# A recommender tower with pairwise feature products: all seven chunks of layer 1 in full precision, and another order of ScalarE's copies

## The chip, the core and the metric

One core of a Trainium2 chip runs the kernel. The metric is the device time of the whole launch in microseconds (us), lower is better.

## What is computed

For each of 1024 rows of a batch, 39 embeddings of 16 numbers are looked up in 39 tables (`ids` gives the rows). They go through two layers that multiply fields with each other and mix the products, then through a small dense network (512, 256, 1). The layers, cut to what matters:

```python
Xi = inputs                                   # (1024, 39, 16)
for W in (W0, W1):                            # (39*39, 128), (39*128, 128)
    z = jnp.einsum('bmd,bnd->bdmn', X0, Xi)
    z = z.reshape(z.shape[0], z.shape[1], M0 * mi)
    Xi = jnp.einsum('bdp,po->bod', z, W)
    res.append(Xi)
z = jnp.sum(jnp.concatenate(res, axis=1), axis=-1)      # (1024, 256)
h = jnp.maximum(jnp.concatenate([z, dense_ctx], 1) @ W_top1 + b_top1, 0)
h = jnp.maximum(h @ W_top2 + b_top2, 0)
y = h @ W_top3                                          # (1024, 1)
```

All is float32.

## The kernel before, in words

The batch goes through in 32 steps of 32 rows; a step has 32 x 16 = 512 columns (`COLS`). Four steps make a group (128 rows).

**Data.** GpSimd gathers the rows of the tables with indirect DMAs: 9 calls a step into `emb` (L288), of which 6 buffers exist, and 3 more a group into `extra` (L279). SyncE's queue does the rest in order. In each step it waits for the gathers, writes the rows to a scratch area in HBM (`write`, L206 and L208; `write_extra`, L199, once a group), waits until they have landed, and loads them back (`load`) in two arrangements: `first` (L224), 126 partitions with each field three times, and `z` (L226) in four pieces, 126 partitions by 7 chunks, shifted so that chunk by chunk all pairs of fields meet. `PIECES` are the chunks (0), (1, 2), (3, 4), (5, 6). `first` and `z` have three buffers; a load waits until the products of three steps earlier are done.

**Layer 1.** ScalarE copies `first` into PSUM (`copy_first`, L443). VectorE multiplies each piece of `z` by it in place (`multiply_fields`, L549). TensorE multiplies the seven chunks by the weights and adds them up in one PSUM bank (`layer1`). The first three pieces (five chunks) are split: ScalarE rounds the piece to float32r into `high` (`round_high`, L450), VectorE puts the rest into `low` (`take_low`, L558), and TensorE makes three products a chunk (L306 to L308). The weights are split the same way once, at the start (`ws_h`, `ws_l`). The last piece (chunks 5 and 6) is a plain float32 product (L310), which the profile shows as two matmuls a chunk.

**Behind it.** The sum of layer 1 is copied out by ScalarE (`copy_x1`, L456), transposed on TensorE (`turn_x1`, L317) and copied again (`copy_x1t`, L462). `first` itself is transposed too (`turn_x`, L326) and spread by VectorE (`spread_x`, L565). `multiply_layers` (L342) multiplies the two on TensorE in two halves of a step, and ScalarE copies the products of each half into `prod` (`copy_prod`, L471). TensorE makes one half only when ScalarE has copied the half before it.

**Fill.** Between the pieces of layer 1 TensorE has three places, `fill(s, 0)` to `fill(s, 2)`. In them it does layer 2 (L356) of an older group: 4, 5 and 4 fields in three of four steps, none in a step whose number divides by 4. In the steps from 12, 20 and 28 on it also does blocks of the dense network (`top_layers`) of two groups: four blocks L375/L379, two blocks L384, one block L388. ScalarE ends each block (`end_top`: L489, L492, L494), and TensorE begins the next one only then. `TOP_BLOCKS` says how many in each of four steps; block i of a step goes to place i. The last two groups of the dense network and the last group of layer 2 come after the loop.

**The order.** Each engine's order is written out. In step s TensorE does piece 0, turn_x1(s-1), fill 0, piece 1, half 0 of multiply_layers(s-1), fill 1, piece 2, half 1, turn_x(s), fill 2, piece 3. ScalarE's loop (L509) is:

```python
                if s:
                    copy_x1(s - 1)
                    copy_x1t(s - 1)
                if s + 1 < STEPS:
                    copy_first(s + 1)
                    round_high(s + 1, 0)
                    round_high(s + 1, 1)
                end_fill(s, 0)
                if s:
                    copy_prod(s - 1, 0)
                if s + 1 < STEPS:
                    round_high(s + 1, 2)
                end_fill(s, 1)
                if s:
                    copy_prod(s - 1, 1)
                end_fill(s, 2)
```

VectorE does in a step: multiply 0, multiply 1, low 0, multiply 2, low 1, multiply 3, low 2, spread_x(s-1). L80, L269 and L606 are waits and stores around the program.

Of the kernel before, what the change touches and what calls it, by code (L numbers as in the profile page):

```python
# [8 lines left out]
F32R = mybir.dt.float32r  # L9
BF16 = mybir.dt.bfloat16  # L10
# [43 lines left out]
SPLIT = 3  # L54
SPLIT_CHUNKS = sum(len(p) for p in PIECES[:SPLIT])
# [14 lines left out]
TOP_BLOCKS = (3, 2, 1, 1)  # L70
# [8 lines left out]
def build(nc, ids, tables, dense, w0a, w0b, w1, wt1, wt1d, wt2, wt3, b1, b2, eye_d, own_d, x_d, out):  # L79
    with ExitStack() as ctx:  # L80
# [16 lines left out]
        ws_h = sb("ws_h", [P, CHUNKS, NO], F32R)  # L97
        ws_l = sb("ws_l", [P, CHUNKS, NO], F32R)
# [11 lines left out]
        high = sb("high", [P, 2, SPLIT_CHUNKS, COLS], F32R)  # L110
        low = sb("low", [P, SPLIT_CHUNKS, COLS], F32R)
# [44 lines left out]
        split_high = sem("split_high")  # L156
        split_low = sem("split_low")
# [136 lines left out]
        def _(pe):  # L294
            def layer1(s, piece):
                out_ps = x1_ps[s % 2]
                if piece == 0 and s >= 2:
                    pe.wait_ge(x1t_ready, s - 1)
                if piece < SPLIT:
                    pe.wait_ge(split_low, SPLIT * s + piece + 1)  # L300
                else:
                    pe.wait_ge(made, NP * s + piece + 1)
                for c in PIECES[piece]:
                    start, stop = c == 0, c == CHUNKS - 1
# [87 lines left out]
            def fill(s, i):  # L392
# [5 lines left out]
                if i < len(blocks):  # L398
                    top_layers(u, blocks[i])
# [4 lines left out]
            pe.wait_ge(ws_ready, 3)  # L404
            for s in range(STEPS):
                layer1(s, 0)
                if s:
                    turn_x1(s - 1)
                fill(s, 0)
# [3 lines left out]
                fill(s, 1)  # L413
# [3 lines left out]
                turn_x(s)  # L417
                fill(s, 2)
                layer1(s, 3)
# [18 lines left out]
        def _(act):  # L438
# [5 lines left out]

            def round_high(s, piece):
                act.wait_ge(made, NP * s + piece + 1)
                if s >= 2:
                    act.wait_ge(used, NP * (s - 2) + piece + 1)
                at = chunks_of(piece)
                nc.scalar.copy(high[0:K, s % 2, at, :], z[0:K, s % ZS, at, :]).then_inc(split_high, 1)  # L450
# [46 lines left out]
            def end_fill(s, i):  # L497
                u, blocks = top_blocks_in(s)
                if i < len(blocks):
                    end_top(u, blocks[i])  # L500
# [3 lines left out]
            act.wait_ge(ws_ready, 1)  # L504
            nc.scalar.copy(ws_h[:, :, :], ws_a[:, :, :]).then_inc(ws_ready, 1)
            copy_first(0)
            for piece in range(SPLIT):
                round_high(0, piece)
            for s in range(STEPS):  # L509
                if s:  # L510
                    copy_x1(s - 1)
                    copy_x1t(s - 1)
                if s + 1 < STEPS:
                    copy_first(s + 1)
                    round_high(s + 1, 0)
                    round_high(s + 1, 1)
                end_fill(s, 0)
                if s:
                    copy_prod(s - 1, 0)
                if s + 1 < STEPS:  # L520
                    round_high(s + 1, 2)
                end_fill(s, 1)
# [138 lines left out]
```

## Time and profile before

| | |
|---|---|
| Median of 3 runs | 506.72 us (505.92 to 506.86) |
| Time of the profiled execution | 507.27 us |
| Its span, first to last instruction | 505.4 us |
| Mean granted TensorE clock | 0.929 |
| TensorE matmuls busy | 427.3 us (85%) |
| VectorE busy | 254.9 us (50%) |
| ScalarE busy | 199.4 us (39%) |
| GpSimd busy | 335.5 us (66%) |
| DMA, mean rate | 155 GB/s, 78.29 MB |

Busy shares are averages over the whole span. A matmul is shown from its start to its modelled end, so that neighbours overlap: what one takes of TensorE is read from the start of one to the start of the next. A timeline merges neighbouring instructions of the same kind ("x4"). "idle before <-" is the time in which an engine had nothing to run ahead of an instruction, and what ended it. The transfers of a DMA are not in the timeline; SPq rows are their issues.

### The profile page before, as it was taken

The numbers are of one execution on the slowest core, as the hardware profiler recorded it, in microseconds if no ns is written. First come the engines' busy times: TensorE is split into PE (matmuls) and PEld (weight loads), VectorE is DVE, ScalarE is ACT, GpSimd is POOL, SyncE is SP. The second block draws the span as 40 slices with busy tenths as digits, with TensorE's granted clock in tenths as the row PEclk, the third lists the DMA queues.
The fourth block names the chain that finished last, engine by engine and source line by source line (L and its number), as shares of the span: only waits on it lengthen the run. The fifth ranks groups of instructions, "written<-read, shape, count | busy, mean of one in ns | idle before, by whom it ended". The sixth has DMA issues, their size and how long they took to land.

```text
span 505.4 us, 6598 instructions
## 1 busy us (share of the span) xinstructions
PE 427.3 (85%) x2412; PEld 312.3 (62%) x2412; DVE 254.9 (50%) x263; ACT 199.4 (39%) x309; POOL 335.5 (66%) x316
## 2 busy tenths in 40 slices
PE   7945476548898889899999888699999786999997
PEld 7933354336675557567776656477767663677695
DVE  2052455535556565655666656646667545356000
ACT  1021243333444444444455444344455344244322
POOL 6777777777777777777778777777777777200000
PEclk9977777788799889999999999899999899899999
DMA  3187677876656665666566666656665666550000
GB/s 99 33 212 195 175 187 173 198 186 185 176 162 179 177 189 155 202 182 181 162 181 174 185 164 177 183 169 163 185 183 152 165 180 179 177 164 1 1 1 0
DMA packets 51802, 78.29 MB, mean 155 GB/s; under 512 B 13141, under 2 KB 31066, under 8 KB 51770
## 3 DMA queue, kind: packets, MB, share of 16 engines
q1 hardware_dynamic: 41786, 75.29, 50.8%
q0 software_dynamic: 9984, 2.58, 5.8%
q8 instruction: 19, 0.31, 0.3%
q14 instruction: 13, 0.11, 0.1%
HBM read 73.49 MB, written 4.35 MB: 154 GB/s over the span
## 4 chain that ended last, share of the span: by engine, by line
POOL 29%; DMA 27%; SPq 18%; PE 15%; issue 10%; ACT 0%; DVE 0%; POOLq 0%
POOL emb L288 26%; DMA rows<-emb 21%; SPq L226 9%; PE l_ps L356 4%; DMA emb<-in_tables,rows_at 3%; POOL extra L279 3%; SPq L224 3%; SPq L199 3%; SPq L206 2%; DMA z<-rows 2%; PE x_ps L310 1%; PE prod_ps L342 1%; PE mlp_ps L379 1%; PE mlp_ps L384 1%; PE x_ps L306 1%
## 5 line engine op out<-in xcount | busy, mean ns | idle before, releaser
L288 POOL DMA_INDIRECT emb<-in_tables,rows_at x288 | 309.1, 1073 | 87.7 <-issue 86.5
L549 DVE TENSOR_TENSOR z<-z,first_ps 126x1024 f32<-126x1024 f32 (+1 forms) x128 | 138.0, 1085 | 188.9 <-DMA z<-rows 133.5
L450 ACT CAST high<-z 126x1024 fp32r<-126x1024 f32 (+1 forms) x96 | 86.8, 905 | 118.9 <-DVE z L549 115.0
L558 DVE TENSOR_TENSOR low<-z,high 126x1024 fp32r<-126x1024 f32 (+1 forms) x96 | 100.1, 1043 | 12.9 <-PE x_ps L308 12.8
L306 PE MATMUL x_ps<-high,ws_h 126*128 126x512 f32 x160 | 86.7, 542 | 11.9 <-DVE low L558 11.9
L342 PE MATMUL prod_ps<-xb,x1t 64*128 64x160 f32 x512 | 55.7, 339 | 48.3 <-ACT prod L471 48.3
L356 PE MATMUL l_ps<-prod,w_sb 128*128 128x128 f32 x624 | 85.0, 284 | 0.0
L342 PEld LDWEIGHTS prod_ps<-xb,x1t 64*128 64x128 f32 x512 | 39.3, 198 | 72.9 <-ACT prod L471 55.7
L356 PEld LDWEIGHTS l_ps<-prod,w_sb 128*128 128x128 f32 x624 | 77.1, 196 | 3.6 <-issue 3.6
L310 PE MATMUL x_ps<-z,ws_a 126*128 126x512 f32 x128 | 67.6, 655 | 0.0
L307 PE MATMUL x_ps<-high,ws_l 126*128 126x512 f32 x160 | 65.9, 412 | 0.0
L308 PE MATMUL x_ps<-low,ws_h 126*128 126x512 f32 x160 | 65.8, 411 | 0.0
L471 ACT COPY prod<-prod_ps 128x640 f32<-128x640 f32 x64 | 44.0, 688 | 27.4 <-PE prod_ps L342 27.4
L306 PEld LDWEIGHTS x_ps<-high,ws_h 126*128 126x128 f32 x160 | 32.1, 201 | 27.7 <-issue 15.5
L456 ACT COPY x<-x_ps 128x512 f32<-128x512 f32 x32 | 18.8, 587 | 60.3 <-PE x_ps L310 60.3
L307 PEld LDWEIGHTS x_ps<-high,ws_l 126*128 126x128 f32 x160 | 32.1, 200 | 11.6 <-issue 7.7
L310 PEld LDWEIGHTS x_ps<-z,ws_a 126*128 126x128 f32 x128 | 25.3, 218 | 18.8 <-issue 18.7
L308 PEld LDWEIGHTS x_ps<-low,ws_h 126*128 126x128 f32 x160 | 31.6, 198 | 7.8
L443 ACT COPY first_ps<-first 126x512 f32<-126x512 f32 x32 | 19.0, 594 | 35.2 <-DMA first<-rows 35.2
L279 POOL DMA_INDIRECT extra<-in_tables,rows_at x24 | 26.2, 1091 | 9.6 <-issue 7.0
L565 DVE TENSOR_TENSOR xb<-x_ps,own 128x624 f32<-128x624 f32 x32 | 25.7, 802 | 11.8 <-PE x_ps L326 11.4
L462 ACT COPY x1t<-x_ps 128x512 f32<-128x512 f32 x32 | 18.8, 586 | 23.7 <-PE x_ps L317 23.6
(38 smaller groups left out, 233.4 us busy)
## 6 DMA issues: line engine op xcount, KB each, us to landing
z<-rows SPq DMA_DIRECT2D x96, 504.0 KB
first<-rows SPq DMA_DIRECT2D x32, 252.0 KB
z<-rows SPq DMA_DIRECT2D x32, 252.0 KB
emb<-in_tables,rows_at POOLq DMA_INDIRECT x288
rows<-emb SPq DMA_DIRECT2D x32, 72.0 KB
w_sb<-in_w SPq DMA_DIRECT2D x3, 640.0 KB, 10.5
rows<-emb SPq DMA_DIRECT2D x32, 54.0 KB
weights<-in_wt SPq DMA_DIRECT2D x2, 512.0 KB
```

The source lines that it names most:

```text
L226: sp.dma_start(z[0:K, s % ZS, chunks_of(piece), :].rearrange("p c e -> p (c e)"), rows_of(s, CHUNKS, chunks[0], len(chunks))).then_inc(loa ...
L288: pool.indirect_dma_start(emb[:, s % EMBS, j, :], None, tables, bass.IndirectOffsetOnAxis(ap=rows_at[:, g, at:at + 1].bitcast(U32), axis=0 ...
L306: nc.tensor.matmul(out_ps[:, :], ws_h[0:K, c, :], high[0:K, s % 2, c, :], start=start, stop=False)
L307: nc.tensor.matmul(out_ps[:, :], ws_l[0:K, c, :], high[0:K, s % 2, c, :], start=False, stop=False)
L308: last = nc.tensor.matmul(out_ps[:, :], ws_h[0:K, c, :], low[0:K, c, :], start=False, stop=stop)
L310: last = nc.tensor.matmul(out_ps[:, :], ws_a[0:K, c, :], z[0:K, s % ZS, c, :], start=start, stop=stop)
L342: last = nc.tensor.matmul(prod_ps[:, q, i * OWNERS * NM:(i + 1) * OWNERS * NM], x1t[r, s % 2, g, :], xb[r, s % 2, g, :, :].rearrange("p b ...
L356: last = nc.tensor.matmul(l2_ps[:, 0:GB], w1_sb[:, m, :], prod[:, g % 2, m, :], start=m == 0, stop=m == NF - 1)
L450: nc.scalar.copy(high[0:K, s % 2, at, :], z[0:K, s % ZS, at, :]).then_inc(split_high, 1)
L471: nc.scalar.copy(prod[:, g % 2, :, b:b + STEP // 2].rearrange("p m (q b) -> p m q b", q=STRIPS), prod_ps[:, :, 0:2 * OWNERS * NM].rearrang ...
L549: nc.vector.tensor_tensor(z[0:K, s % ZS, at, :], z[0:K, s % ZS, at, :], first_ps[0:K, :].unsqueeze(1).broadcast_to([K, n, COLS]), ALU.mult ...
L558: nc.vector.tensor_tensor(low[0:K, at, :], z[0:K, s % ZS, at, :], high[0:K, s % 2, at, :], ALU.subtract).then_inc(split_low, 1)
```

## The change

All seven chunks are multiplied as plain float32, so `high`, `low`, `ws_h`, `ws_l` and their casts and subtractions go. The orders of TensorE, ScalarE and VectorE are written anew: TensorE does turn_x ahead of turn_x1, and the fill places come one later in the step, behind both halves of `multiply_layers` and behind piece 3. ScalarE does all copies of step s-1 first, and `copy_first(s + 1)` last. Blocks of the dense network go to places 0 and 2, two in a step. VectorE does spread_x(s) behind its four multiplies.

```diff
-SPLIT = 3
-SPLIT_CHUNKS = sum(len(p) for p in PIECES[:SPLIT])
-TOP_BLOCKS = (3, 2, 1, 1)
+TOP_BLOCKS = (2, 2, 2, 1)
+TOP_PLACES = (0, 2)
...
             def layer1(s, piece):
-                if piece < SPLIT:
-                    pe.wait_ge(split_low, SPLIT * s + piece + 1)
-                else:
-                    pe.wait_ge(made, NP * s + piece + 1)
+                pe.wait_ge(made, NP * s + piece + 1)
                 for c in PIECES[piece]:
-                    if piece < SPLIT:
-                        nc.tensor.matmul(out_ps[:, :], ws_h[0:K, c, :], high[0:K, s % 2, c, :], start=start, stop=False)
-                        nc.tensor.matmul(out_ps[:, :], ws_l[0:K, c, :], high[0:K, s % 2, c, :], start=False, stop=False)
-                        last = nc.tensor.matmul(out_ps[:, :], ws_h[0:K, c, :], low[0:K, c, :], start=False, stop=stop)
-                    else:
-                        last = nc.tensor.matmul(out_ps[:, :], ws_a[0:K, c, :], z[0:K, s % ZS, c, :],
-                                                start=start, stop=stop)
+                    last = nc.tensor.matmul(out_ps[:, :], ws_a[0:K, c, :], z[0:K, s % ZS, c, :],
+                                            start=c == 0, stop=c == CHUNKS - 1)
...
                 u, blocks = top_blocks_in(s)
-                if i < len(blocks):
-                    top_layers(u, blocks[i])
+                if i in TOP_PLACES[:len(blocks)]:
+                    top_layers(u, blocks[TOP_PLACES.index(i)])
...
             for s in range(STEPS):
                 layer1(s, 0)
+                turn_x(s)
                 if s:
                     turn_x1(s - 1)
-                fill(s, 0)
                 layer1(s, 1)
                 if s:
                     multiply_layers(s - 1, 0)
-                fill(s, 1)
+                fill(s, 0)
                 layer1(s, 2)
                 if s:
                     multiply_layers(s - 1, 1)
-                turn_x(s)
+                fill(s, 1)
+                layer1(s, 3)
                 fill(s, 2)
-                layer1(s, 3)
...
-            def round_high(s, piece):
...
             for s in range(STEPS):
                 if s:
                     copy_x1(s - 1)
+                    end_fill(s - 1, 2)
                     copy_x1t(s - 1)
+                    copy_prod(s - 1, 0)
+                end_fill(s, 0)
+                if s:
+                    copy_prod(s - 1, 1)
+                end_fill(s, 1)
                 if s + 1 < STEPS:
                     copy_first(s + 1)
-                    round_high(s + 1, 0)
-                    round_high(s + 1, 1)
-                end_fill(s, 0)
-                if s:
-                    copy_prod(s - 1, 0)
-                if s + 1 < STEPS:
-                    round_high(s + 1, 2)
-                end_fill(s, 1)
-                if s:
-                    copy_prod(s - 1, 1)
-                end_fill(s, 2)
...
-            def take_low(s, piece):
...
-            for s in range(STEPS + 1):
-                if s < STEPS:
-                    multiply_fields(s, 0)
-                    multiply_fields(s, 1)
-                    take_low(s, 0)
-                    multiply_fields(s, 2)
-                    take_low(s, 1)
-                    multiply_fields(s, 3)
-                    take_low(s, 2)
-                if s:
-                    spread_x(s - 1)
+            for s in range(STEPS):
+                for piece in range(NP):
+                    multiply_fields(s, piece)
+                spread_x(s)
```

## Rows read from the trace of the kernel before

**Rows 1.** the waits: engine, line, waited for: us in total, times, longest us

```profile
POOL emb L288 <- issue: 86.5, 284, 0.3
...
PE prod_ps L342 <- ACT prod L471: 48.3, 16, 7.5
...
POOL emb L288 <- DMA rows<-emb: 1.2, 4, 0.3
```

**Rows 2.** the DMA queue's own waits (SyncE), same columns

```profile
SPq L224 <- DMA rows<-emb: 136.8, 32, 8.0
```

**Rows 3.** groups by line, shapes apart: busy us, mean ns, idle before, releasers

```profile
L288 POOL DMA_INDIRECT emb<-in_tables,rows_at x288 | 309.1, 1073 | 87.7 <-issue 86.5 <-DMA rows<-emb 1.2
```

**Rows 4.** timeline, VectorE and GpSimd: start us, duration us, engine, line, operation

```profile
292.57 1.22 DVE L549 TENSOR_TENSOR z<-z,first_ps 126x1024 f32<-126x1024 f32 x1 [2.13 <-DMA z<-rows]
...
293.24 0.94 POOL L288 DMA_INDIRECT emb<-in_tables,rows_at  x1 [0.30 <-issue]
...
298.42 1.22 DVE L558 TENSOR_TENSOR low<-z,high 126x1024 fp32r<-126x1024 f32 x1
298.49 1.96 POOL L288 DMA_INDIRECT emb<-in_tables,rows_at  x1 [0.30 <-issue]
```

**Rows 5.** timeline of SyncE's issues of `first`, steps 20, 21, 22, 24, 28, 31

```profile
298.17 0.82 SPq L224 DMA_DIRECT2D first<-rows  x1
...
310.81 0.82 SPq L224 DMA_DIRECT2D first<-rows  x1
...
323.16 0.82 SPq L224 DMA_DIRECT2D first<-rows  x1
...
349.92 0.82 SPq L224 DMA_DIRECT2D first<-rows  x1
...
404.23 0.82 SPq L224 DMA_DIRECT2D first<-rows  x1
...
441.95 0.82 SPq L224 DMA_DIRECT2D first<-rows  x1
```

**Rows 6.** timeline, all engines, 417 to 429 us, around step 28

```profile
417.12 0.82 SPq L224 DMA_DIRECT2D first<-rows  x1
...
425.51 1.22 DVE L549 TENSOR_TENSOR z<-z,first_ps 126x1024 f32<-126x1024 f32 x1 [2.79 <-DMA z<-rows]
...
426.77 1.04 ACT L450 CAST high<-z 126x1024 fp32r<-126x1024 f32 x1 [3.40 <-DVE z L549]
...
427.72 0.47 ACT L489 ACTIVATE h<-mlp_ps,b_sb 128x256 f32<-128x256 f32 x1
...
428.24 1.22 PE L375 MATMUL mlp_ps<-dense_sb,weights 16*128 16x256 f32 x2 [4.39 <-ACT h L489]
```

**Rows 7.** timeline of TensorE, steps 29 to 31

```profile
441.02 0.69 PE L375 MATMUL mlp_ps<-dense_sb,weights 16*128 16x256 f32 x2
...
442.42 0.58 PE L306 MATMUL x_ps<-high,ws_h 126*128 126x512 f32 x1
...
451.43 1.88 PE L310 MATMUL x_ps<-z,ws_a 126*128 126x512 f32 x4
...
453.38 0.39 PE L307 MATMUL x_ps<-high,ws_l 126*128 126x512 f32 x1
453.61 0.40 PE L308 MATMUL x_ps<-low,ws_h 126*128 126x512 f32 x1
453.99 0.66 PE L317 MATMUL x_ps<-eye,x 128*128 128x128 f32 x4
454.48 1.06 PE L356 MATMUL l_ps<-prod,w_sb 128*128 128x128 f32 x8
...
476.34 1.88 PE L310 MATMUL x_ps<-z,ws_a 126*128 126x512 f32 x4
```

**Rows 8.** the chain that ended last, in order of time: start, us, what

```profile
42.52 8.96 DMA emb<-in_tables,rows_at
```

**Rows 9.** busy us (count) by stretch, then granted clock, DMA share, GB per s

```profile
427.00:433.00 6.00, 4.76 (x11) 3.37 (x12) 3.83 (x4) 3.20 (x5) 4.78 (x5) 0.53 0.37 97
```

More of the change, by code:

```diff
@@ L8 @@
 F32 = mybir.dt.float32
-F32R = mybir.dt.float32r
-BF16 = mybir.dt.bfloat16
 I32 = mybir.dt.int32
@@ L443, in copy_first @@
                 nc.scalar.copy(first_ps[0:K, :], first[0:K, s % ZS, :]).then_inc(first_ready, 1)
-            def round_high(s, piece):
[L446 to L450, printed above, removed]
             def copy_x1(s):
@@ L498, in end_fill @@
                 u, blocks = top_blocks_in(s)
-                if i < len(blocks):
-                    end_top(u, blocks[i])
+                if i in TOP_PLACES[:len(blocks)]:
+                    end_top(u, blocks[TOP_PLACES.index(i)])
                 if i == len(L2_FIELDS) - 1 and layer2_in(s) is not None and s % GROUP == GROUP - 1:
                     copy_outs(layer2_in(s))
-            act.wait_ge(ws_ready, 1)
-            nc.scalar.copy(ws_h[:, :, :], ws_a[:, :, :]).then_inc(ws_ready, 1)
             copy_first(0)
-            for piece in range(SPLIT):
-                round_high(0, piece)
             for s in range(STEPS):
@@ L511, in _ @@
                     copy_x1(s - 1)
+                    end_fill(s - 1, 2)
                     copy_x1t(s - 1)
+                    copy_prod(s - 1, 0)
[3 more added lines that the diff above has]
+                end_fill(s, 1)
                 if s + 1 < STEPS:
                     copy_first(s + 1)
-                    round_high(s + 1, 0)
-                    round_high(s + 1, 1)
-                end_fill(s, 0)
-                if s:
-                    copy_prod(s - 1, 0)
-                if s + 1 < STEPS:
-                    round_high(s + 1, 2)
-                end_fill(s, 1)
-                if s:
-                    copy_prod(s - 1, 1)
-                end_fill(s, 2)
             end = STEPS - 1
             copy_x1(end)
+            end_fill(end, 2)
             end_top(3, 0)
@@ L551, in multiply_fields @@
                                         ALU.mult).then_inc(made, 1)
-            def take_low(s, piece):
-                at = chunks_of(piece)
-                dve.wait_ge(split_high, SPLIT * s + piece + 1)
-                if s:
-                    dve.wait_ge(used, NP * (s - 1) + piece + 1)
-                nc.vector.tensor_tensor(low[0:K, at, :], z[0:K, s % ZS, at, :], high[0:K, s % 2, at, :],
-                                        ALU.subtract).then_inc(split_low, 1)
             def spread_x(s):
@@ L586, in _ @@
             nc.vector.tensor_tensor(ws_a[:, :, :], ws_a[:, :, :], ws_b[:, :, :], ALU.add).then_inc(ws_ready, 1)
-            dve.wait_ge(ws_ready, 2)
-            nc.vector.tensor_tensor(ws_l[:, :, :], ws_a[:, :, :], ws_h[:, :, :], ALU.subtract).then_inc(ws_ready, 1)
-            for s in range(STEPS + 1):
-                if s < STEPS:
-                    multiply_fields(s, 0)
-                    multiply_fields(s, 1)
-                    take_low(s, 0)
-                    multiply_fields(s, 2)
-                    take_low(s, 1)
-                    multiply_fields(s, 3)
-                    take_low(s, 2)
-                if s:
-                    spread_x(s - 1)
+            for s in range(STEPS):
+                for piece in range(NP):
+                    multiply_fields(s, piece)
+                spread_x(s)
 def kernel(**inputs):
```

9 lines of the change are left out of this document (1 added, 8 removed).

## The prediction

> **What bounds the kernel now.** I read the waits first, then GpSimd's line, then the feed of data, then one late step in the timeline. Small differences count only from 0.2% (1.0 us), about what a measurement of this kernel can tell from none.
>
> The waits show two things [rows 1]. GpSimd hardly ever waits for a buffer (1.2 us); its other gaps are 0.3 us of issue, so it runs at its own pace for the whole feed. And TensorE loses 48.3 us before the multiplications of a finished step, waiting for ScalarE's copy of the products, although ScalarE is lightly used. SyncE's largest wait is for the landing of its own writes of rows, once in each step [rows 2].
>
> GpSimd's gathers take 1073 ns on average [rows 3], but most take 0.94. The timeline says why [rows 4]: a gather beside the multiply L549 (one operand in SBUF, one in PSUM) takes 0.94; a gather that starts within the subtraction L558 (both operands in SBUF) takes 1.96. I looked at all the long ones: nearly every one begins inside an L558 and ends some 0.8 us after it. The excess over 0.94 is 288 x 0.13 = 37 us on the embedding gathers alone.
>
> The feed is a loop on SyncE: write the rows of a step, wait until they have landed, issue five loads, next step. The issues of `first` mark it [rows 5]. Steps 20 to 24 take 51.75 us, a plain step (21 to 22) 12.35. There SyncE issues its next write as soon as its loads are out, so this is the loop's own pace, not GpSimd's. From 24 to 28 it needs 54.3 us, because by then GpSimd has used up its lead and SyncE waits for gathers.
>
> Around step 28 one sees the coupling [rows 6]. ScalarE must take up step 29 (cast L450 at 426.77) before it may end the top layer's block of step 28 (L489, 427.72), and TensorE, idle for 4.39 us, resumes at 428.24. All that time its own work of step 28 was ready; what it waited for is the next step's data, multiplied by L549 at 425.51. So TensorE runs most of a step behind its input: step 29's second piece is multiplied at 426.7 but used at 442.42 [rows 7].
>
> **The change, part by part.**
>
> Gathers. L558 vanishes, so each call should cost 0.94 + 0.30 us. On the path this counts at two places only. Up to 42.5 us the chain runs over GpSimd, and only then over landings [rows 8]. In that stretch I found four long gathers, 3.1 us in excess of 0.94, of which 0.6 lies beside the addition of ws_a and ws_b, which stays: 2.5 us gained, between 0 and 4. Between, the loop keeps its pace: nothing. From step 24 the loop keeps it too: to step 29 it takes 51.75 + 12.35 = 64.1 us in place of 417.12 - 349.92 = 67.2 [rows 5, 6]: 3.1 us. Together step 29's data come 5.6 us sooner, between 0 (the loop never profits) and some 8.
> The Trainium skill speaks against this part: its page "SBUF — State Buffer", section "Who interferes with whom", infers that a tensor_tensor with two SBUF inputs doesn't stall the generation of descriptors. By it the 5.6 would be 0. The two gathers in rows 4 say otherwise.
>
> Layer 1 in full precision. A split product comes every 0.235 us (453.38 to 453.61), three to a chunk: 0.70. L310's two full-precision chunks take from 451.43 to about 453.14 (L307 at 453.38 less the L306 before it): 1.71, or 0.853 a chunk [rows 7]. Five chunks in 32 steps make TensorE's work 160 x 0.15 = 24 us larger. Against it, a change of kind costs a gap: L308 should be through at 453.85, L317 starts at 453.99. With a like one on entry, some 0.26 us in each of three pieces, that gives back nearly all (0.78 of 0.76 a step). I take +0.3 a step, between 0 and 0.76.
> The page "FP8 and Floating Point Precision" of the Trainium skill, section "TensorE Precision Notes", has true fp32 make four passes. At 0.235 each that would be 0.94 a chunk and 0.6 us more in each step; the row's 0.853 is what I use.
>
> Casts and subtractions: gone from ScalarE and VectorE, where nothing behind them is late except the above. The splitting of the weights goes too; it ended at 11 us, long before the first product, so nothing.
>
> The order. ScalarE now does copy_x1, copy_x1t and both copies of products before copy_first of the next step. TensorE needs no data of step s+1 to end step s. This is the large term. What is late next is the input itself, or TensorE's own work. Behind copy_first, now last, only VectorE's multiply waits: copy of products 0.69, copy_first 0.59, L549 0.69, about 2.2 us with handovers. It is hidden by TensorE's fill 1, piece 3 and fill 2 (3.7 us); in one step of four, without layer 2, only by piece 3 (1.7), 0.5 us open, but there the data come later than that. So nothing, at most 0.5 in step 28. turn_x moves ahead, and VectorE's spread_x stands directly behind its four multiplies: its input is ready, nothing. SyncE's waits for free buffers end sooner, and its queue and GpSimd's keep their order: nothing else.
>
> The sum, along step 29. Its second piece is multiplied at 425.51 + 1.22 - 5.6 = 421.1. TensorE is there already: step 28's second piece comes a step sooner (12.9 us), and its work from there to step 29's is about 12. From here TensorE is the bound. Before, from piece 1 of step 29 to L310 of step 31 took 476.34 - 442.42 = 33.9 us [rows 7]. Added: two blocks of the top layers, which the old places had done before (441.02 to the first split product, about 1.6 each): +3.2. Already done: one transposition (453.99 to 454.48), -0.5. Form of the products: +0.8. That makes 37.4, so L310 of step 31 starts at 458.5 and ends at 460.2. Then come four fields of layer 2 that stood ahead of it (454.48's kind, 0.9), and the old tail, 505.4 - 478.05 = 27.35, +0.1 for a copy less covered. End: 488.55, 16.85 less than the span of 505.4. The profiled execution's time was 507.27, so 490.4. The median of the runs shown lies 0.55 lower: 489.9.
>
> **The rivals.**
>
> 1. The feed doesn't profit (the page's rule above; or gathers are freed but the loop's landings stay late). Then only the order counts, 5.6 us later: 495.5. For it: between steps 20 and 24 the loop is bound by landings, not gathers. Against: rows 4, and the slower stretch 24 to 28.
>
> 2. The feed gains more than I say, since calls that are never held up let each write start the moment it may. The limit is then TensorE: two late steps with a block each took 451.43 to 476.34, 12.45 each, about 11 without the block; steps 24 to 27, one of them without layer 2 (2.9 less), need some 41 us where the loop takes 51.75. Less 2 us of lag from the steps 20 to 23, that is up to 8 us: 482. Against: the loop is bound by landings.
>
> 3. The clock falls, and the kernel gets slower. From 427 to 433 us the granted clock was 0.53, mostly the 1.2 GHz level, right behind TensorE's 4.39 us without work [rows 9]. If TensorE, now ahead of its data, stood idle ahead of steps 28 to 31, its 67 us of work from there to the end would run partly at that level. It decides at 16.85 us of work at the lower level, a quarter of that stretch; with half of it the end is at 524. Against: from step 29 TensorE has no wait of over 0.5 us in my sum, and before it caught up at full clock from 433 on. A mild form (one fall of some 6 us of work at the lower level, as in rows 9) costs 3 us: 493.
> The Trainium skill's "TensorE: Matmul & The Clock Gate", section "Why this matters for your kernels", also warns that idle stretches between bursts of matmuls lower the clock. The trace agrees once, in rows 9.
>
> 4. The order doesn't detach TensorE, as copy_first at the end is on the path after all: the 2.2 us above in each of the last four steps, 8.8 us in all: 498.7.
>
> **How the numbers follow.** Forecast 0.55; the feed doesn't profit 0.18; it gains more 0.09; clock 0.11, of which 0.04 make it slower than before; order 0.04; something small that cancels all 0.03, a third of it within 0.2%, the rest slower. Range: from rival 2 (482) to rival 1 with 1.5 us for the form of the products on top, 497. That leaves out about 2 in 10: half of rival 2, rival 4, most of the clock's share. Faster 0.93, same 0.01, slower 0.06.
>
> **What would show it.** The mean of the gathers falls from 1073 ns to about 950, with long ones only beside L586. The wait of TensorE for the products' copy falls from 48.3 us to under 10. `first` of step 28 is issued near 399 instead of 404.23; its pace from 20 to 24 stays at 51 to 52. L310 of step 31 begins near 458 instead of 476.34. A full-precision chunk takes 0.853. The forecast is wrong if the waits for loads grow by as much as the others fall, if the feed's pace changes in either direction in the middle, or if the granted clock is below 0.95 behind 400 us.

## The result and the profile after

The changed kernel takes 489.77 us (median of 4 runs, 486.35 to 491.58), the one before 506.32 (4 runs, 503.32 to 506.86): a ratio of 0.968, 95% interval 0.960 to 0.975. The forecast was 489.9. The profiled execution took 488.1 us with a span of 486.3, 19.1 less than the span of before; in the forecast's own terms that is 2.3 less than its 488.55. So the total came out, but two of its terms did not, as the profile shows. An execution that took over 1.5% more than the fastest of its kernel counts as a slow one, and all ratios and medians below are of the others.

The page of the changed kernel, engines and granted clock in 40 slices:

```profile
PE 437.7 (90%) x2252; PEld 275.3 (57%) x2252; DVE 163.2 (34%) x166; ACT 117.8 (24%) x212; POOL 294.9 (61%) x316
...
PEclk9997887989999999999999999999999999999999
```

TensorE is busier (437.7 against 427.3 us) in a shorter span, and from the tenth slice on the granted clock is at nine tenths or more (1.00 from 150 to 480 us). The longest waits (columns as in rows 1):

```profile
DVE z L517 <- DMA z<-rows: 197.3, 94, 16.6
...
PE x_ps L293 <- DVE z L517: 41.4, 27, 5.9
```

The wait for ScalarE's copy of the products, 48.3 us before [rows 1], is gone from the list. What TensorE waits for now is its own input: L293, the full-precision product, for VectorE's multiply L517, 41.4 us. VectorE in turn waits for loads. SyncE's own waits:

```profile
SPq L216 <- DMA rows<-emb: 154.7, 32, 8.2
...
SPq L198 <- DMA emb<-in_tables,rows_at: 18.7, 3, 8.8
```

The landing of the written rows costs SyncE more than before (154.7 against 136.8 [rows 2]). It waits less for gathers, 18.7 us against 56.9, and stands the longer in its own loop. The row of before:

```profile
SPq L206 <- DMA emb<-in_tables,rows_at: 56.9, 12, 9.9
```

The gathers (columns as in rows 3):

```profile
L280 POOL DMA_INDIRECT emb<-in_tables,rows_at x288 | 271.9, 944 | 87.8 <-issue 86.3 <-DMA rows<-emb 1.5
```

944 ns against 1073 [rows 3]: nothing holds them up any more. The issues of `first`, steps 20, 24, 28 and 29:

```profile
294.54 0.82 SPq L216 DMA_DIRECT2D first<-rows  x1
...
346.82 0.82 SPq L216 DMA_DIRECT2D first<-rows  x1
...
396.23 0.82 SPq L216 DMA_DIRECT2D first<-rows  x1
...
408.09 0.82 SPq L216 DMA_DIRECT2D first<-rows  x1
```

Steps 20 to 24 take 52.3 us, as before (51.75 [rows 5]); steps 24 to 28 take 49.4, and before 54.3. Step 28's is issued at 396.2, where the forecast had it near 399; step 29's at 408.1, 9.0 us sooner than before where 5.6 were forecast. The timeline around step 28, all engines:

```profile
403.93 1.22 DVE L517 TENSOR_TENSOR z<-z,first_ps 126x1024 f32<-126x1024 f32 x1 [1.88 <-DMA z<-rows]
...
405.20 1.98 PE L293 MATMUL x_ps<-z,ws_a 126*128 126x512 f32 x4 [1.04 <-DVE z L517]
...
407.98 0.69 ACT L447 COPY prod<-prod_ps 128x640 f32<-128x640 f32 x1 [3.19 <-PE prod_ps L325]
...
412.72 0.59 ACT L426 COPY first_ps<-first 126x512 f32<-126x512 f32 x1
...
413.35 0.69 DVE L517 TENSOR_TENSOR z<-z,first_ps 126x512 f32<-126x512 f32 x1 [3.73 <-ACT first_ps L426]
```

Here the two kernels differ most. VectorE multiplies step 28's piece 1 at 403.93, and TensorE takes it at 405.20, 1.04 us after it ran out of work. ScalarE copies the products (L447 at 407.98) and only later takes up step 29 (L426 at 412.72). TensorE reaches piece 1 of step 29 at 417.25 (next fence). Before, that piece was multiplied at 425.5 and used at 442.4 [rows 6, 7]. From 405 on TensorE has no gap until the loop's end:

```profile
417.25 1.88 PE L293 MATMUL x_ps<-z,ws_a 126*128 126x512 f32 x4
419.06 0.81 PE L325 MATMUL prod_ps<-xb,x1t 64*128 64x160 f32 x8
...
420.89 0.69 PE L358 MATMUL mlp_ps<-dense_sb,weights 16*128 16x256 f32 x2
...
422.48 1.88 PE L293 MATMUL x_ps<-z,ws_a 126*128 126x512 f32 x4
...
426.26 1.88 PE L293 MATMUL x_ps<-z,ws_a 126*128 126x512 f32 x4
427.98 1.06 PE L339 MATMUL l_ps<-prod,w_sb 128*128 128x128 f32 x8
...
441.34 1.88 PE L293 MATMUL x_ps<-z,ws_a 126*128 126x512 f32 x4
...
455.88 1.88 PE L293 MATMUL x_ps<-z,ws_a 126*128 126x512 f32 x4
...
459.01 0.48 PE L358 MATMUL mlp_ps<-dense_sb,weights 16*128 16x128 f32 x2 [0.35 <-ACT outs L457]
```

(L293 products, L325 multiply_layers, L339 layer 2, L358 and L362 a block of the dense network.) From 417.25 to the start of step 31's last piece (455.88) it takes 38.6 us. Then come the four fields of layer 2 and a wait of 0.35 us for ScalarE's copy of `outs`.

### The profile page after: what moved, and what is told of

The parts are those of the page before. It is cut to its first block, busy times and chain, and to the rows that moved or that the text cites. A ratio compares the mean times of both kernels' runs of the same rounds, so it can differ in the third digit from the quotient of the medians.

```text
span 486.3 us, 5901 instructions
## 1 busy us (share of the span) xinstructions
PE 437.7 (90%) x2252; PEld 275.3 (57%) x2252; DVE 163.2 (34%) x166; ACT 117.8 (24%) x212; POOL 294.9 (61%) x316
## 4 chain that ended last, share of the span: by engine, by line
DMA 45%; SPq 28%; PE 16%; POOL 6%; issue 4%; ACT 0%; DVE 0%
DMA rows<-emb 38%; SPq L218 14%; POOL emb L280 5%; DMA z<-rows 5%; PE x_ps L293 5%; SPq L216 5%; SPq L198 4%; PE l_ps L339 4%; SPq L191 4%; PE prod_ps L325 2%; PE mlp_ps L362 1%; PE mlp_ps L367 1%; DMA emb<-in_tables,rows_at 1%; PE mlp_ps L358 1%; POOL extra L271 1%
## 5 line engine op out<-in xcount | busy, mean ns | idle before, releaser
L280 POOL DMA_INDIRECT emb<-in_tables,rows_at x288 | 271.9, 944 | 87.8 <-issue 86.3
L293 PE MATMUL x_ps<-z,ws_a 126*128 126x512 f32 x448 | 223.6, 616 | 41.7 <-DVE z L517 41.4
L517 DVE TENSOR_TENSOR z<-z,first_ps 126x1024 f32<-126x1024 f32 (+1 forms) x128 | 138.0, 1087 | 274.5 <-DMA z<-rows 197.3
L293 PEld LDWEIGHTS x_ps<-z,ws_a 126*128 126x128 f32 x448 | 77.8, 193 | 106.7 <-issue 79.2
L339 PEld LDWEIGHTS l_ps<-prod,w_sb 128*128 128x128 f32 x624 | 76.4, 191 | 17.2 <-issue 17.2
L339 PE MATMUL l_ps<-prod,w_sb 128*128 128x128 f32 x624 | 84.7, 282 | 0.0
L447 ACT COPY prod<-prod_ps 128x640 f32<-128x640 f32 x64 | 44.3, 692 | 150.6 <-PE prod_ps L325 142.8
L325 PEld LDWEIGHTS prod_ps<-xb,x1t 64*128 64x128 f32 x512 | 36.9, 187 | 48.0 <-issue 47.8
L325 PE MATMUL prod_ps<-xb,x1t 64*128 64x160 f32 x512 | 52.4, 323 | 0.0
L426 ACT COPY first_ps<-first 126x512 f32<-126x512 f32 x32 | 19.0, 593 | 57.5 <-DMA first<-rows 57.5
L309 PEld LDWEIGHTS x_ps<-eye,first 126*128 126x128 f32 x128 | 17.2, 150 | 18.8 <-issue 18.8
L386 PE MATMUL x_ps<-eye 128*128 128x128 f32 x192 | 24.7, 297 | 3.4 <-DMA own<-in_own 3.4
L432 ACT COPY x<-x_ps 128x512 f32<-128x512 f32 x32 | 18.7, 585 | 35.7 <-PE x_ps L293 35.7
L386 PEld LDWEIGHTS x_ps<-eye 128*128 128x128 f32 x192 | 24.5, 213 | 3.4 <-DMA own<-in_own 3.4
L300 PE MATMUL x_ps<-eye,x 128*128 128x128 f32 x128 | 21.1, 291 | 0.0
L309 PE MATMUL x_ps<-eye,first 126*128 126x126 f32 x128 | 20.7, 288 | 0.0
L300 PEld LDWEIGHTS x_ps<-eye,x 128*128 128x128 f32 x128 | 16.6, 152 | 0.0
L362 PE MATMUL mlp_ps<-outs,weights 128*128 128x256 f32 (+1 forms) x64 | 16.4, 379 | 0.0
```

What stands on the lines that cost most here:

```text
L280: pool.indirect_dma_start(emb[:, s % EMBS, j, :], None, tables, bass.IndirectOffsetOnAxis(ap=rows_at[:, g, at:at + 1].bitcast(U32), axis=0 ...
L300: last = nc.tensor.transpose(x1_ps[s % 2][:, g * P:(g + 1) * P], x1[:, s % 2, g * P:(g + 1) * P], eye[:, :])
L309: last = nc.tensor.transpose(x_ps[:, g * K:(g + 1) * K], first[0:K, s % ZS, g * P:(g + 1) * P], eye[0:K, 0:K])
L325: last = nc.tensor.matmul(prod_ps[:, q, i * OWNERS * NM:(i + 1) * OWNERS * NM], x1t[r, s % 2, g, :], xb[r, s % 2, g, :, :].rearrange("p b ...
L339: last = nc.tensor.matmul(l2_ps[:, 0:GB], w1_sb[:, m, :], prod[:, g % 2, m, :], start=m == 0, stop=m == NF - 1)
L386: nc.tensor.matmul(x1_ps[0][:, 0:P], eye[:, :], eye[:, :], start=True, stop=True)
```

## The experiments

The runs were made in three groups, each on a chip of its own and with the kernel before beside them; its median was 508.4, 508.6 and 504.4 us. To the first belong the order alone, full precision alone and the first pair with spare subtractions; to the third, writing ahead from step 4 and from step 8 and in the kernel before; to the second, the rest. All ratios are to the kernel before of the same group. The changed kernel's 0.968 is the mark to compare with; it was run again only in the second group, so that the others are set against it across chips.

**The order alone.** The kernel before, with the new order of the three engines and the split products kept. ScalarE's casts had to find places: those of pieces 1 and 2 stand in the step that uses them.

```diff
             for s in range(STEPS):
                 if s:
                     copy_x1(s - 1)
+                    round_high(s, 1)
+                    end_fill(s - 1, 2)
                     copy_x1t(s - 1)
-                if s + 1 < STEPS:
-                    copy_first(s + 1)
-                    round_high(s + 1, 0)
-                    round_high(s + 1, 1)
-                end_fill(s, 0)
-                if s:
+                    round_high(s, 2)
                     copy_prod(s - 1, 0)
+                end_fill(s, 0)
...
+                if s + 1 < STEPS:
+                    copy_first(s + 1)
+                    round_high(s + 1, 0)
```

> The new order of all three engines, with the split products kept. Theory (two separate gains): ScalarE no longer stands between step s and its end, so the time falls to about 495 (some 11 us), the gathers still average about 1070 ns, first of step 28 is issued as before near 404, and TensorE's wait for the copy of the products falls from 48 us to under 10. Rival (the gain is that of the freed gathers, or of the simpler products): 505 to 507.

Measured: 498.2 us against 508.4, ratio 0.979 (0.970 to 0.988), 10.2 us less. The gathers stay long, and no wait of TensorE for the products' copy is left in the list of its waits:

```profile
L290 POOL DMA_INDIRECT emb<-in_tables,rows_at x288 | 310.9, 1080 | 87.8 <-issue 85.7 <-DMA rows<-emb 2.1
```

`first` of step 28 is issued at 403.7, as before (404.2 [rows 5]). So the order brings its part without any gain in the feed, and about as much as expected. What TensorE waits for now is its own input, VectorE's `low` (67.6 us in 43 waits). The run also gives a price for the form of the products. Here are the last pieces of layer 1 in steps 29, 30 and 31:

```profile
439.36 1.88 PE L312 MATMUL x_ps<-z,ws_a 126*128 126x512 f32 x4
...
453.65 1.88 PE L312 MATMUL x_ps<-z,ws_a 126*128 126x512 f32 x4
...
467.40 1.02 PE L312 MATMUL x_ps<-z,ws_a 126*128 126x512 f32 x2
```

They are 14.29 and 13.75 us apart; in the changed kernel 15.08 (426.26 to 441.34) and 14.54 (to 455.88), with the same work between them and no wait in either. Full precision costs TensorE 0.79 us a step.

**Full precision alone.** All seven chunks as in the change, but every engine's order as before.

```diff
                 if s + 1 < STEPS:
                     copy_first(s + 1)
-                    round_high(s + 1, 0)
-                    round_high(s + 1, 1)
                 end_fill(s, 0)
                 if s:
                     copy_prod(s - 1, 0)
-                if s + 1 < STEPS:
-                    round_high(s + 1, 2)
```

> All seven chunks in full precision, with the old order of the engines. Theory: gathers average about 945 ns, first of step 28 is issued 6 to 9 us sooner than 404, but TensorE still waits some 40 us for the copy of the products, so the time is 497 to 500. Rival (the order alone brought it): 505 or more, since TensorE has 24 us more of work.

Measured: 496.3 us, ratio 0.975 (0.964 to 0.986), more than expected. The gathers average 948 ns, `first` of step 28 is issued at 400.3. What I had wrong is the wait. The lines of `multiply_layers` (L323):

```profile
PEld prod_ps L323 <- ACT prod L445: 14.7, 11, 2.3
...
PE prod_ps L323 <- ACT prod L445: 2.1, 4, 0.9
...
PE prod_ps L323 <- issue: 23.4, 13, 3.6
```

I expected 40 us of waiting for ScalarE's copy. It is 15 us for the weight loads and 2 for the matmuls. The casts were most of ScalarE's tie: each waited for VectorE's multiply of a piece of the next step, and the one of rows 6 began 8.4 us behind the issue of that step's loads, while copy_first alone waits only for `first`, which ScalarE took up at 420.54 there, 3.4 us behind its issue.

The last line is a wait too, although the profile names no releaser for it. One of its 13 cases:

```profile
67.08 0.80 DVE L523 TENSOR_TENSOR xb<-x_ps,own 128x624 f32<-128x624 f32 x1
...
67.99 0.81 PE L323 MATMUL prod_ps<-xb,x1t 64*128 64x160 f32 x8 [3.47 <-issue]
```

TensorE starts 0.1 us after VectorE's `spread_x` (L523) has ended, and so it does in all 13 cases. In the old order spread_x(s-1) stands behind VectorE's four multiplies of step s, and so behind the loads of step s. So with the casts gone TensorE is still tied to the next step's data, now through VectorE: 27 us, with 3.6 that the profile does put down to L523. The changed kernel does spread_x(s) in its own step, and none of TensorE's waits there ends with it. Full precision thus loosens ScalarE's tie as well. By the ratios alone one can't tell whether the two gains overlap: 2.1% and 2.5% together would make 4.6%, the change has 3.2%, and each of the three is known to about 1%.

**ScalarE's order alone put back.** The changed kernel with `copy_first(s + 1)` ahead of the products' copies.

```diff
                     copy_x1t(s - 1)
+                if s + 1 < STEPS:
+                    copy_first(s + 1)
+                if s:
                     copy_prod(s - 1, 0)
...
-                if s + 1 < STEPS:
-                    copy_first(s + 1)
```

> The changed kernel, with ScalarE's copy of first for the next step put back ahead of the copies of products; TensorE's order stays new. Theory (with the casts gone, only this copy couples a step to the next one's data, which come 3.3 us behind their issue): TensorE waits for the products' copy again, some 10 to 25 us in all, and the ratio is 0.975 to 0.985, 3 to 8 us slower than the changed kernel. Rival (ScalarE's order means nothing once the casts are gone): as the changed kernel, within 0.005.

Measured: 498.3 us, ratio 0.980 (0.974 to 0.986). The changed kernel, beside it on the same chip, is the next one:

> The changed kernel once more, beside the others on the same chip: ratio 0.960 to 0.975, as first measured (0.968).

Measured: 493.5 us, ratio 0.968 (0.960 to 0.975). So ScalarE's order is worth 4.8 us by the medians, though the intervals touch. The wait is back in the kernel with `copy_first` early:

```profile
PEld prod_ps L325 <- ACT prod L447: 55.2, 22, 6.5
...
PE prod_ps L325 <- ACT prod L447: 37.6, 14, 5.7
```

Of the two lines the one of the weight loads runs ahead of the other; either is above what was expected, and larger than in the old order, where the same copy costs 15. The new order of TensorE and VectorE without ScalarE's brings nothing: 0.980 against 0.975 for the old one, within the intervals. The waits say why: the one for spread_x is gone, and the one for ScalarE's copy has taken its place. TensorE's waits for VectorE and ScalarE in the loop come to 45 us in the old order (27 for spread_x, 10 for products of `z`, 8 for ScalarE) and to 47 here (38 for ScalarE, 9 for `z`). ScalarE's new order without the other two was not run.

**Are the gathers held up by VectorE's operands?** The changed kernel with three subtractions a step that nobody reads, in the sizes of the removed ones; first with both operands in SBUF, then with one in PSUM.

```diff
+            def spare_work(piece):
+                at = chunks_of(piece)
+                n = len(PIECES[piece])
+                nc.vector.tensor_tensor(spare_out[0:K, at, :], spare[0:K, 0:n, :],
+                                        spare[0:K, 0:n, :], ALU.subtract)
...
-                for piece in range(NP):
-                    multiply_fields(s, piece)
+                multiply_fields(s, 0)
+                multiply_fields(s, 1)
+                spare_work(0)
+                multiply_fields(s, 2)
+                spare_work(1)
+                spare_work(2)
+                multiply_fields(s, 3)
```

In the second run the second operand is `first_ps`, spread over the chunks as in the multiply.

> The changed kernel, with three subtractions in each step that nobody reads, in the sizes of those that were removed, both operands in SBUF. Theory: gathers average about 1070 ns again, first of step 28 is issued 5 to 9 us later than the changed kernel's 396, and the time is 494 to 498. Rival (the page's inference: such an operation doesn't hold up the gathers' descriptors): gathers 945 ns, time 489 to 491.

> The same three spare subtractions, but one operand in PSUM. Theory (what counts is where the operands lie, not how busy VectorE is): gathers about 945 ns, first of step 28 near 396, time 489 to 491. Rival (VectorE's load itself delays gathers or the feed): as with both operands in SBUF, 494 to 498.

The gathers, both in SBUF, then one in PSUM:

```profile
L282 POOL DMA_INDIRECT emb<-in_tables,rows_at x288 | 291.3, 1012 | 87.8 <-issue 87.5 <-DMA rows<-extra 0.3
```

```profile
L282 POOL DMA_INDIRECT emb<-in_tables,rows_at x288 | 272.7, 947 | 87.8 <-issue 85.4 <-DMA rows<-emb 2.1 <-DMA rows<-extra 0.3
```

1012 against 947 ns, with the same VectorE work in the same places: it is where the operands lie. The time does not tell them apart: 490.5 us (ratio 0.965, 0.956 to 0.974) and 487.6 (0.961, 0.949 to 0.973). SyncE waits 20.6 us for gathers in the one and 20.0 in the other, so at 1012 ns GpSimd still keeps ahead of the loop. This run was no test of the price, since only half of the delay came back (38 gathers of over 1 us, where the kernel before has 60): the third subtraction stood ahead of a multiply that waits for its load.

**The same, where the old ones stood.** Both operands in SBUF, the third subtraction behind the last multiply.

```diff
-                for piece in range(NP):
-                    multiply_fields(s, piece)
+                multiply_fields(s, 0)
+                multiply_fields(s, 1)
+                spare_work(s, 0)
+                multiply_fields(s, 2)
+                spare_work(s, 1)
+                multiply_fields(s, 3)
+                spare_work(s, 2)
```

Here each subtraction also waits until the one of the same piece in the step before is done, as they write to the same place.

> As the run with spare subtractions of two SBUF operands, but each stands where the removed one stood, the third behind the last multiply. Theory: long gathers as before the change, mean 1070 ns, GpSimd ends near 425 to 433, first of step 28 at 400 to 405, 4 to 8 us slower than the changed kernel. Rival (freed gathers bring nothing): gathers long, but the time that of the changed kernel, within 3 us.

Measured: 501.7 us (4 runs, 500.6 to 502.1), ratio 0.986 (0.980 to 0.993), against 493.5 (489.3 to 495.4) for the changed kernel on the same chip: 8.2 us, just above what was expected. The gathers are as long as before the change (62 of over 1 us), and two of them show the mechanism, one beside a multiply, one beside a subtraction:

```profile
L283 POOL DMA_INDIRECT emb<-in_tables,rows_at x288 | 313.7, 1089 | 87.8 <-issue 86.6 <-DMA rows<-emb 1.2
```

```profile
428.72 1.22 DVE L520 TENSOR_TENSOR z<-z,first_ps 126x1024 f32<-126x1024 f32 x1 [0.55 <-DMA z<-rows]
...
429.34 0.95 POOL L283 DMA_INDIRECT emb<-in_tables,rows_at  x1 [0.30 <-issue]
...
432.13 1.22 DVE L529 TENSOR_TENSOR spare_out<-spare 126x1024 f32<-126x1024 f32 x1
...
432.20 1.96 POOL L283 DMA_INDIRECT emb<-in_tables,rows_at  x1 [0.30 <-issue]
```

L529 ends at 433.35, the gather that began within it at 434.16, 0.8 us later. SyncE now waits for gathers again (L201; 20.2 us in the changed kernel beside it), and less for landings (L219):

```profile
SPq L219 <- DMA rows<-emb: 118.9, 32, 7.1
SPq L201 <- DMA emb<-in_tables,rows_at: 82.1, 15, 9.3
```

Not all of the 8.2 us lies in the feed, however. By the two traces, step 31's `first` comes 4.7 us later (443.9 against 439.2) and its last piece starts 3.2 us later (466.4 against 463.2). The rest of the gap in the profiled spans (499.7 against 493.6) is TensorE's clock in the last ten microseconds:

```profile
490.00:500.00 10.00, 6.95 (x30) 5.56 (x28) 0.00 (x0) 1.73 (x5) 0.00 (x0) 0.66 0.00 0
```

0.66 there, where the changed kernel's profile on the same chip has 1.00 to its end. Whether the clock falls in all four runs isn't known, as only one was profiled.

Nor does this run part two causes. The subtractions lengthen the gathers, but they also take VectorE's time at these places, and spread_x stands behind the third of them. The run that would part them, one operand in PSUM at the same places, was not made. With the work ahead of the last multiply instead, VectorE's time alone cost nothing that shows (487.6 us). So the long gathers' own price lies somewhere up to 8.2 us.

**The feed's loop.** The changed kernel, but SyncE writes the rows of step s+1 before it issues the loads of step s. The semaphores of the writes are doubled, so that each wait is for one step alone. In the first seven steps SyncE also loads weights, behind the loads of the step.

```diff
+            write_next(0)
             for s in range(STEPS):
-                if s % GROUP == 0:
...
-                    write_extra(s // GROUP)
-                write(s)
+                if s + 1 < STEPS:
+                    write_next(s + 1)
                 load(s)
```

> The changed kernel, with SyncE writing the rows of step s+1 ahead of the loads of step s, so that no load waits for a write that stands behind the loads of the step before. Theory (the feed's pace is the landing of its writes, one at a time): the pace of first falls from 12.9 us a step to 11 or less until buffers fill, TensorE becomes the bound over nearly all of the span, and the time falls to 450 to 470. Rival (the feed is bound by the DMA engines' rate): pace and time as in the changed kernel.

Measured: 475.5 us (473.7 to 478.3), ratio 0.937 (0.930 to 0.944): faster than both kernels, though less than expected. SyncE no longer waits for landings, but for gathers:

```profile
SPq L198 <- DMA emb<-in_tables,rows_at: 200.7, 32, 10.6
```

The stretches (TensorE's busy time comes first behind the length, then the weight loads, VectorE, ScalarE and GpSimd, the granted clock, the share of the DMA engines and the rate in GB/s):

```profile
100.00:200.00 100.00, 95.18 (x489) 56.39 (x489) 42.48 (x42) 27.14 (x47) 75.63 (x80) 1.00 0.75 202
200.00:300.00 100.00, 99.82 (x508) 60.97 (x506) 39.50 (x41) 29.26 (x53) 75.66 (x80) 1.00 0.68 187
300.00:400.00 100.00, 99.82 (x508) 60.92 (x506) 39.81 (x42) 28.86 (x52) 70.91 (x75) 1.00 0.69 189
```

From 200 us on TensorE is busy for 99.82 of each 100 us. It is the bound from step 12's second piece on, and only the first 100 us still wait for data (TensorE is busy for 55.4 of the 80 us from 20 on). So the loop did pace the changed kernel up to its last steps, and the DMA engines did not: their share rises from 0.67 in the changed kernel beside it to 0.75 (100 to 200 us). About half of the gain lies behind step 12: from its second piece to the start of step 31's last one TensorE takes 248.9 us (192.6 to 441.5) against 259.5. The other half lies ahead of it, and the next runs show that it isn't all due to writing ahead.

**When to begin.** In that run the first loads are issued at 32 us in place of 22, since they stand behind a write that waits for the second step's gathers. Two runs begin with the writes ahead at step 4 and at step 8 only. Up to there the order is the old one but for one thing, which the edit brings along: the weights are now loaded behind the write of the next step, no longer ahead of it.

```diff
-                if s + 1 < STEPS:
+                if s >= 4 and s + 1 < STEPS:
                     write_next(s + 1)
                 load(s)
+                if s < 4:
+                    write_next(s + 1)
```

> Writes one step ahead, but only from step 4 on, where the gathers have a lead; the first loads then don't wait for a gather of the next step. Theory (the first of those two orders lost some 8 us at the start, and TensorE is the bound behind it): 8 us faster than with writes ahead from the start, ratio 0.915 to 0.93. Rival (GpSimd's pace rules the middle, so the start is won and given back): ratio 0.935, as before.

> The same from step 8 on. Theory: steps 4 to 8 keep the slow pace of the feed, so it lies between the one from step 4 on and the changed kernel: ratio 0.93 to 0.945. Rival (from step 8 the feed catches up before the end, TensorE having idled meanwhile at no cost): equal to the one from step 4 on.

Measured: 0.945 (0.936 to 0.954) and 0.941 (0.932 to 0.949), 474.6 and 473.7 us. In both, the rival held. From step 4 on, the start is won and given back: the loads of step 8 come at 134.0 us, and with writes ahead from the start at 132.4. With writes ahead from the start, step 12's second piece is used at 192.6, from step 4 at 192.9 and from step 8 at 190.6.

But the second run was to keep the slow pace up to step 8, and it doesn't: its loads of step 7 come at 117.7, where the changed kernel has 130.3 (and no profile of a kernel with full-precision products and the old loop has less than 123.8). Nothing is written ahead up to there, and the place of the weight loads is all that the edit changes in SyncE's order of these steps. From the load of step 4 to the second write of step 5, in the changed kernel and in this run:

```profile
84.73 0.82 SPq L216 DMA_DIRECT2D first<-rows  x1
...
92.71 0.42 SPq L200 DMA_DIRECT2D rows<-emb  x1
```

```profile
77.21 0.82 SPq L216 DMA_DIRECT2D first<-rows  x1
...
82.17 0.47 SPq L200 DMA_DIRECT2D rows<-emb  x1
```

In the first, one load of weights and two of biases are issued in between, and the write goes out 8.0 us behind the step's first load, in the second 5.0 us. What the changed kernel would gain by this alone was not run, nor what writing ahead gains without it. Behind step 8 writing ahead does speed up the feed: from there to step 28 the loads come every 12.3 us in the run with writes ahead from the start, and every 13.0 in the changed kernel beside it. There GpSimd's gathers and TensorE keep about the same pace; from 200 us on TensorE alone is busy for 99.82 of each 100 us with writes ahead from the start or from step 4, and for 97.85 and 99.82 of the two stretches from step 8.

**The same loop in the kernel before.** Writes ahead from step 4 on, and up to there the weight loads behind the next write, as in the run above.

```diff
             for s in range(STEPS):
-                if s % GROUP == 0:
...
-                write(s)
+                if s >= 4 and s + 1 < STEPS:
+                    write_next(s + 1)
                 load(s)
+                if s < 4:
+                    write_next(s + 1)
```

> The kernel before, with nothing but the writes one step ahead from step 4 on. Theory (gathers held up by the subtractions pace this feed at some 13.4 us a step, and ScalarE still ties TensorE to the next step's data): little gain, ratio 0.97 to 0.995. Rival (the landing of the writes was what bound the kernel before, whatever the rest): ratio 0.93 to 0.95, as for the changed kernel.

Measured: 515.9 us, ratio 1.027 (1.013 to 1.042), slower than either expected:

```profile
SPq L206 <- DMA emb<-in_tables,rows_at: 232.5, 32, 9.9
...
SPq L224 <- DMA rows<-emb: 3.4, 4, 1.1
```

SyncE has no wait for landings to speak of, but 232 us of waiting for gathers. A load of step s now stands behind the write of s+1, and so behind gathers that VectorE's subtractions hold up. The loads of step 3 still come 5.1 us sooner than before (64.4 against 69.5), but `first` of step 28 is issued at 412.5 instead of 404.2, and with the old order of ScalarE TensorE needs step 29's data on top: it waits 56.5 us for the copy of the products. So the loop over the landing was not all that bound the kernel before; in the changed one it is, with the weight loads in it, what is left.

## Why the prediction came out

The total is right to 0.1 us, and that is luck. By the trace, TensorE takes up step 29's second piece 3.9 us sooner than forecast (417.25 against 421.1), its work from there to step 31's last piece is 1.2 us longer (38.6 against 37.4), and the tail 0.4: 2.3 less in the span. That the median is met all the same comes from the runs themselves: it lies 1.7 us above the profiled execution, where the forecast put it 0.55 below. On another chip the same kernel's median was 493.5.

- **The coupling through ScalarE.** Right, and the largest part, as forecast (rival 1, the order without any gain in the feed, was put at 495.5, which is 11.2 us below the median of the kernel before). The order alone gave 10.2 us. What I did not see is that the casts were most of ScalarE's tie, and that VectorE's spread_x, behind the multiplies, tied TensorE to the next step's data too, though it showed only with the casts gone. The prediction put the move of spread_x at nothing.
- **The step "The order", what hides copy_first.** Right: no wait of TensorE for the products' copy is left. Without ScalarE's order the rest of the new order brings nothing.
- **Gathers held up by L558.** Right in the mechanism: a mean of about 950 ns forecast and 944 found, 947 with one operand in PSUM, 1089 with both in SBUF at the old places. The Trainium skill's inference that such an operation leaves the descriptors alone ("SBUF — State Buffer", "Who interferes with whom") does not fit these indirect gathers; the measurement decides. A gather also reads its row numbers (`rows_at`) from SBUF, and which part of it is held up no run here shows.
- **What they bring to the feed: mis-sized.** Step 29 came 9.0 us sooner in the profiled run, not 5.6; of the difference 2.3 lies between steps 24 and 28, where the loop ran at 49.4 instead of the 51.75 I carried over from the four steps before. That pace isn't fixed: in the second profile of the changed kernel the same four steps took 51.4, and step 29 came at 415.4, only 1.7 sooner than in the profile of the kernel before. With the long gathers put back at the old places it cost 8.2 us in the medians, VectorE's own time included; 3.2 of it are seen in the trace at TensorE's last pieces and some 3 are the clock at the end.
- **The form of the products: mis-sized.** I took +0.3 us a step, between 0 and 0.76; it is 0.79, just above the bound. The step that failed is "that gives back nearly all". (The 1.71 us for two chunks are 0.855 a chunk, not 0.853.) A gap at the change of kind is there (0.14 us at the exit to L317), but full-precision pieces have one too: two chunks take 1.81 us from 417.25 to 419.06 ahead of L325, and 1.72 from 426.26 to 427.98 ahead of L339. And the like gap on entry, which I had not read from a row, isn't there: the block ahead of a split piece takes 1.59 us (441.02 [rows 7] to the start of L307 below, less a product's 0.235), ahead of a full-precision one also 1.59 (420.89 to 422.48). Over three steps that is 1.5 us, and TensorE's 38.6 us from step 29's second piece against the 37.4 of the sum show 1.2 of it.

```profile
442.84 0.39 PE L307 MATMUL x_ps<-high,ws_l 126*128 126x512 f32 x1
```

- **The bound.** Right in kind: TensorE at the end, the feed before. It was the bound from step 28's second piece (405.2), not from step 29's, because the feed came sooner. The four passes of the Trainium skill ("FP8 and Floating Point Precision", "TensorE Precision Notes"), at a split product's 0.235 us each, make an estimate of 0.94 for the chunk; the profile shows 0.86 (1.72 for two), so the measured figure is the one to use.
- **The rivals.** Rival 1: in the medians the freed gathers seem to pay, with the reserve above; in the feed of a single profile it can look as if they didn't. Rival 2 was true in part in the profiled run, whose feed gained 3.4 us more than forecast. Rival 3, the clock: 1.00 from 150 to 480 us in the changed kernel. Rival 4: not seen.

Left open: how much of the feed's pace differs from run to run by itself. Two profiles of one and the same kernel, on two chips, have step 29's loads 7.3 us apart, and that is more than the whole term.

## What to carry to other kernels

Ask of every in-order engine what it must do of the next step before it may end this one; here ScalarE, 39% busy, held up TensorE, 85% busy, and the new order was worth some 10 us of 506. Two engines can hold the same tie, and the second shows only when the first is gone; a wait put down to "issue" can be one of them, so see what ends just ahead of it. Before a shared loop is rebuilt, find which of its waits ends last in that kernel: the writes ahead, with the weight loads moved, gained 3% on top of the change and lost 3% without it. And list everything that an edit of the order moves: here the weight loads went along, and they were part of the gain. When a forecast hits, check its terms: this one had two misses of opposite sign, and the spread of the runs made up the rest.

## What the runs showed of the hardware

A VectorE operation of two tensors (126 x 1024, float32) with both operands in SBUF holds up an indirect gather of GpSimd that begins within it, until 0.8 us after its end (1.96 in place of 0.94 us for one that begins at its start); one with an operand in PSUM doesn't (a mean of 947 ns with the same work). It depends on what overlaps, not on how much VectorE works: 38 gathers of over 1 us with the same work in another place, 62 at the old one.

A full-precision product of 126 x 512 costs TensorE 0.86 us a chunk, three split ones 0.70. The split is thus faster by some 0.15 us a chunk on TensorE, and it cost 56% more time on VectorE (254.9 us busy against 163.2) and the gathers' delay on top.
